# Two layers of graph attention: the last group finished in halves, norms moved to GpSimd, slots chosen anew

### What does this kernel compute?

```python
# layer 0
scores = einsum('bqhd,bkhd->bhqk', q, k) * scale + (adj + adj)
p = softmax(where(any(scores != 0, -1), scores, -inf)); p = nan_to_num(p)
x = layernorm(x + (einsum('bhqk,bkhd->bqhd', p, v) @ Wo.T + bo))
# layer 1
scores = einsum('bhqd,bhkd->bhqk', q, k) / sqrt(HD) + beta * adj
scores = where(adj > 0, scores, -9e15)
x = layernorm(x + einsum('bhqk,bhkd->bhqd', softmax(scores), v))
```

### Which lines change?

- `normalise_rows`: the four layer norms of the first graph in layer 1 go from VectorE (slots 44 to 47 of the last unit) to GpSimd, after its inverse deviation.
- The rows of the last group are finished half by half: half 0 (the first 256 query rows) has its own reciprocal at slot 44, its transposes ahead of the sum of the last wave, its residual on GpSimd, and its mean and shift ahead of half 1's. The row statistics are taken in two parts (256 and 128 columns) rather than three of 128.
- `WEIGH_AT` goes from (7, 11) to (8, 8), `LAST_WEIGH_AT` from (1, 6, 7) to (3, 7, 8): the sums of turned and of moved probabilities stand behind one another in one slot.
- Side jobs get other slots, and a product for k is no longer spread over two.

```diff
-PARTS = {"x": 1, "q": 1, "k": 2, "v": 1, "n": 1, "w": 1, "r": 1, "m": 1}
+PARTS = {"x": 1, "q": 1, "k": 1, "v": 1, "n": 1, "w": 1, "r": 1, "m": 1}
...
     (0, 0): [
-        ("v", "own", 0, 0), ("v", "own", 1, 4), ("v", "own", 2, 4), ("v", "own", 3, 6),
-        ("k", "own", 1, 7), ("q", "own", 1, 9), ("q", "own", 2, 14), ("k", "own", 2, 18),
...
+        ("v", "own", 0, 0), ("v", "own", 1, 0), ("v", "own", 2, 0), ("v", "own", 3, 1),
+        ("k", "own", 1, 5), ("q", "own", 1, 8), ("q", "own", 2, 13), ("k", "own", 2, 17),
...
     (1, 1): [
-        ("k", "own", 1, 2), ("q", "own", 1, 9), ("k", "own", 2, 14), ("q", "own", 2, 16),
-        ("n", "post", 0, 17), ("n", "post", 1, 21), ("n", "post", 2, 30), ("n", "post", 3, 30),
-        ("m", "own", 0, 41), ("m", "own", 1, 45)],
+        ("k", "own", 1, 2), ("q", "own", 1, 5), ("k", "own", 2, 13), ("n", "post", 0, 17),
+        ("q", "own", 2, 17), ("n", "post", 1, 22), ("n", "post", 2, 30), ("n", "post", 3, 30),
+        ("m", "own", 0, 45), ("m", "own", 1, 46)],
...
-BIAS_SLOTS = (38, 39, 46, 47)
-
-NORM_SLOT = (23, 36)
-
-NORMED_SLOT = (25, 44)
-
-WEIGH_AT = (7, 11)
+BIAS_SLOTS = (41, 43, 46, 47)
+
+NORM_SLOT = (23, 39)
+
+NORMED_SLOT = (25,)
+
+WEIGH_AT = (8, 8)
...
-LAST_WEIGH_AT = (1, 6, 7)
-
-LATE_AT = (40, 43, 47)
+LAST_WEIGH_AT = (3, 7, 8)
+
+LATE_AT = (40, 42, 47)
...
-DVE_LAG = 1
-
-LAST_ON_ACT = (33, 37, 38, 40, 42, 44, 45, 46, 47)
+DVE_LAG = 0
+
+LAST_ON_ACT = (33, 34, 36, 37, 38, 41, 44, 46, 47)
...
+            def normalise_rows(unit, c):
+
+                pool.wait_ge(rstd_out.sem, rstd_out.at(unit, 1))
+                rows = x_rows[:, unit.graph, c, :]
+                pool.tensor_scalar(rows, rows, mean_var[:, c, 0:1], rstd[:, c:c + 1],
+                                   ALU.subtract, ALU.mult).then_inc(normed.sem, 1)
...
                     invert_deviation(post, 1, slice(0, C))
+                    if post.layer:
+                        for c in range(C):
+                            normalise_rows(post, c)
...
                 pool.wait_ge(job_out["m"].sem, half + 1)
                 pool.tensor_tensor(rows[at], out_rows[at], rows[at], ALU.add).then_inc(summed_early.sem, 1)
+            at = (slice(None), slice(0, 2), slice(P * (G - 1), D))
+            pool.wait_ge(job_out["n"].sem, job_out["n"].at(LAST, 1))
+            pool.tensor_tensor(rows[at], out_rows[at], rows[at], ALU.add).then_inc(summed.sem, 1)
...
             units(unit)
+            side_job("n", LAST, 0, 0)
             weigh_late(LAST, C - 1)
-            for todo in last_jobs():
-                side_job(*todo, 0)
+            side_job("n", LAST, 1, 0)
...
+                    if is_last(own) and slot == SLOTS_OF_UNIT - C:
+                        invert(own, G - 1, G, 0)
...
-                        if 0 <= slot - NORMED_SLOT[post.layer] < C:
-                            layer_norm(post, slot - NORMED_SLOT[post.layer])
+                        if not post.layer and 0 <= slot - NORMED_SLOT[0] < C:
+                            layer_norm(post, slot - NORMED_SLOT[0])
...
-            invert(LAST, G - 1)
+            invert(LAST, G - 1, G, 1)
...
+            job("n", LAST, 0)
             for half in range(2):
-                dve.wait_ge(summed_early.sem, half + 1)
-                for c in range(2 * half, 2 * half + 2):
-                    last_stats(c, 0, G - 1)
-            for todo in last_jobs():
-                job(*todo)
-            for half in range(2):
-                add_last_residual(half)
-            for half in range(2):
-                dve.wait_ge(summed.sem, summed.at(LAST, half + 1))
-                for c in range(2 * half, 2 * half + 2):
-                    last_stats(c, G - 1, G)
-                layer_norm_mean(LAST, 2 * half, 2 * half + 2)
-            for half in range(2):
-                shift_rows(half)
+                early_stats(half)
+            last_stats(0)
+            layer_norm_mean(LAST, 0, 2)
+            job("n", LAST, 1)
+            add_last_residual()
+            last_stats(1)
+            shift_rows(0)
+            layer_norm_mean(LAST, 2, C)
+            shift_rows(1)
             layer_norm(LAST, C - 1, done=2)
```

More of the change, by code:

```diff
@@ L139, in column, with values_in @@
     return slice(None), unit.graph, 2 * half + c, slice(GH * g + h, GH * g + h + 1)
+def values_in(unit):
+    return any((kind, whose) == ("v", "own") for kind, whose, _, _ in SCHEDULES[unit.layer, unit.graph])
 def swapped_on_dve(unit, t):
@@ L240, in two_layer_graph_attention @@
         oT = sb("oT", [G, N])
-        stats = sb("stats", [C, G, 6])
+        stats = sb("stats", [C, 2, 6])
         mean_var = sb("mean_var", [C, 2])
@@ L354, in first_steps @@
             return [step if step in range(GH) else (step[0], Unit(0, 0), step[1]) for step in FIRST_STEPS]
-        def last_jobs():
-            return [("n", LAST, half) for half in range(2)]
         def weighed_at(slot, own, post, at):
@@ L401, in seats @@
             units(unit)
-            take("o", LAST, G + 2, slots_before[0] + 1)
-            for n, (kind, its_unit, i) in enumerate(last_jobs()):
-                take(kind, its_unit, i, slots_before[0] + 2 + n)
+            take("n", LAST, 0, slots_before[0] + 1)
+            take("o", LAST, G + 2, slots_before[0] + 2)
+            take("n", LAST, 1, slots_before[0] + 3)
             return taken
@@ L643, in unit @@
                 switching = nxt is not None and nxt.layer != own.layer
+                late_values = post is not None and not post.layer and values_in(own)
                 if post is None:
@@ L646, in unit @@
                         make_bias(own, c)
+                if values_in(own) and not late_values:
                     for g in range(2):
                         place_values(own, g)
-                place_values(own, 2)
+                if not late_values:
+                    place_values(own, 2)
                 if post is None:
@@ L656, in unit @@
                 elif post.layer == 0:
-                    pool.wait_ge(v_placed.sem, v_placed.at(own, G))
+                    pool.wait_ge(v_placed.sem, v_placed.at(own, 0 if late_values else G))
+                    if late_values and not own.layer:
+                        pool.wait_ge(job_out["x"].sem, job_out["x"].at(own, G))
                     find_live_rows(post)
@@ L660, in unit @@
                         spread_inverse(post, g)
+                    if late_values:
+                        for g in range(G):
+                            place_values(own, g)
                     if switching:
@@ L677, in unit @@
                         make_bias(nxt, c)
-                    place_values(nxt, 0)
-                    place_values(nxt, 1)
+                    if not values_in(nxt):
+                        place_values(nxt, 0)
+                        place_values(nxt, 1)
             pool.memset(ident[:], 0.0).then_inc(setup_pool.sem, 1)
@@ L925, in job @@
                         act.wait_ge(v_placed.sem, v_placed.at(unit, 0))
[L926 to L930, removed]
+                        spread_by = unit.before()
+                        if spread_by.layer or not values_in(unit):
+                            spread_by = spread_by.before()
+                        if spread_by.graph >= 0:
+                            act.wait_ge(job_ready["r"].sem, job_ready["r"].at(spread_by, G))
                     act.activation(v_new[:, i, :], ps_job[:, 0:D], ACT.Copy).then_inc(job_out["v"].sem, 1)
@@ L1061, in maxima, with invert @@
                                          minus_max[column(unit, t)]).then_inc(maxed.sem, 1)
-            def invert(unit, first=0, end=G):
-                at = (slice(None), unit.graph, slice(None), slice(GH * first, GH * end))
-                dve.wait_ge(expd.sem, expd.at(unit, GH * C * end))
+            def invert(unit, first=0, end=G, half=None):
+                chunks = slice(None) if half is None else slice(2 * half, 2 * half + 2)
+                at = (slice(None), unit.graph, chunks, slice(GH * first, GH * end))
+                dve.wait_ge(expd.sem, expd.at(unit, GH * C * end if half is None else 2 * GH * (2 * first + half + 1)))
                 if unit.layer and first == 0:
@@ L1115, in job @@
                 elif kind == "n" and is_last(unit):
-                    dve.wait_ge(inverted.sem, inverted.at(unit, 2))
+                    dve.wait_ge(inverted.sem, inverted.at(unit, 2 + i))
                     weigh_rows(i, G - 1, G, ps_job).then_inc(job_out["n"].sem, 1)
@@ L1138, in layer_norm_mean @@
             def layer_norm_mean(unit, first, end):
-                every_stat = C * (G - 1) + end if is_last(unit) else end
+                every_stat = C + end if is_last(unit) else end
                 dve.wait_ge(stats_out.sem, stats_out.at(unit, every_stat))
+                if is_last(unit):
+                    dve.wait_ge(normed.sem, normed.at(unit, 0))
                 carry_wait()
                 for c in range(first, end):
```

(17 more changed lines are left out.)

### Where does the old version spend its time?

How to read it: one execution, slowest core, us unless ns; L and a number is a source line. 1 busy time by engine, 2 the same in 40 slices (tenths; PEclk the granted TensorE clock), 3 DMA queues, 4 the chain that set the end, 5 groups by cost and what they waited for, 6 DMA issues and landing times.

```text
span 303.8 us, 6406 instructions; the slowest of 8 cores (295.9 to 303.8 us)
## 1 busy us (share of the span) xinstructions
PE 276.5 (91%) x2180; PEld 186.8 (61%) x2180; DVE 225.2 (74%) x588; ACT 227.4 (75%) x558; POOL 108.0 (36%) x88
## 2 busy tenths in 40 slices
PE   7889999499999989999999997997899999987880
PEld 7748765267667648747758655854667557544660
DVE  1287578465767695898577969799957968998693
ACT  3447799567978696388778979659868998897762
POOL 0383687111367231728533805012222400221031
PEclk9968999689999995997999999999999999999996
DMA  6982089767085067148223738206624709347022
GB/s 124 288 224 74 2 193 229 159 151 196 6 219 135 2 153 186 26 124 207 88 70 117 178 70 203 60 3 139 140 70 106 173 2 207 73 106 171 6 104 104
DMA packets 18687, 37.11 MB, mean 122 GB/s; under 512 B 4320, under 2 KB 10208, under 8 KB 18656
## 3 DMA queue, kind: packets, MB, share of 16 engines
q1 hardware_dynamic: 18656, 36.72, 49.6%
HBM read 12.06 MB, written 1.57 MB: 45 GB/s over the span
## 4 chain that ended last, share of the span: by engine, by line
PE 68%; DVE 8%; SPq 7%; DMA 6%; ACT 6%; issue 4%; POOL 0%; ACTq 0%; DVEq 0%
PE ps_work L710 28%; PE ps_s L817 15%; PE ps_work L825 10%; SPq L484 7%; PE ps_work L856 6%; PE ps_work L844 6%; DMA moved_probs<-swapped 4%; ACT minus_s L959 3%; DVE minus_s L1059 3%; DMA turned_probs<-in_x_turned_dram 2%; DVE swapped L1077 2%; ACT turned_probs L973 1%; DVE x_rows L1153 1%; PE ps_work L741 1%; DVE stats L1167 1%
## 5 line engine op out<-in xcount | busy, mean ns | idle before, releaser
L959 ACT ACTIVATE minus_s<-minus_s,minus_max 128x512 f32<-128x512 f32 x192 | 137.5, 718 | 34.8 <-DVE minus_max L1059 30.9
L1059 DVE CUSTOM_DVE_ANT_0 minus_s<-ps_s,bias 128x512 f32<-128x512 f32 x192 | 122.8, 685 | 51.4 <-PE ps_s L817 43.4
L825 PEld LDWEIGHTS ps_work<-ident,minus_s 128*128 128x128 f32 x416 | 47.6, 142 | 32.0 <-issue 21.4
L817 PE MATMUL ps_s<-k_sb,q_sb 32*128 32x512 f32 x384 | 65.1, 663 | 1.7 <-DVE minus_max L1059 0.9
L825 PE MATMUL ps_work<-ident,minus_s 128*128 128x128 f32 x416 | 61.2, 280 | 4.3 <-ACT minus_s L959 2.4
L973 ACT ACTIVATE turned_probs<-ps_work 128x512 f32<-128x512 f32 x92 | 53.8, 586 | 9.0 <-PE ps_work L825 8.9
L1077 DVE STREAM_TRANSPOSE swapped<-minus_s 128x512 f32<-128x512 f32 x88 | 57.6, 688 | 2.8 <-ACT minus_s L959 2.7
L959 ACT ACTIVATION_READ_ACCUMULATOR minus_s<-minus_s,minus_max 128x1 f32 x192 | 37.3, 194 | 0.0
L817 PEld LDWEIGHTS ps_s<-k_sb,q_sb 32*128 32x128 f32 x384 | 19.8, 189 | 20.8 <-issue 11.4
L856 PE MATMUL ps_work<-moved_probs,v_sb 128*32 128x256 f32 x352 | 23.0, 405 | 5.7 <-DMA moved_probs<-swapped 5.7
L582 POOL TENSOR_SCALAR bias<-raw 128x512 f32<-128x512 f32 x8 | 15.4, 1927 | 30.6 <-DMA raw<-in_adj_dram 17.0
(11 more groups left out here) (100 smaller groups left out, 341.9 us busy)
## 6 DMA issues: line engine op xcount, KB each, us to landing
moved_probs<-swapped SPq DMA_DIRECT2D x176, 128.0 KB, 2.4
raw<-in_adj_dram SPq DMA_DIRECT2D x7, 512.0 KB, 3.9
x_rows<-in_x_dram SPq DMA_DIRECT2D x2, 768.0 KB, 10.2
out_dram<-x_rows SPq DMA_DIRECT2D x8, 192.0 KB, 1.9
turned_probs<-in_x_turned_dram SPq DMA_DIRECT2D x3, 256.0 KB, 6.6
scratch<-in_x_turned_dram SPq DMA_DIRECT2D x1, 768.0 KB, 8.2
turned_probs<-in_L_gnn_Wv_dram SPq DMA_DIRECT2D x1, 576.0 KB, 9.8
x_rows<-in_L_gnn_Wo_dram SPq DMA_DIRECT2D x1, 576.0 KB, 8.1
```

What stands on the lines that cost most here:

```text
L817: pe.matmul(ps_s[:, t % GH, :], q_sb[rows, g, P * c:P * c + P], k_sb[rows, g, :], start=True, stop=True, tile_position=(HD * h, 0)).then_i ...
L825: mm = pe.transpose(to[:, P * kc:P * kc + P], probs[:, t // GH % HELD, t % GH, P * kc:P * kc + P], ident[:])
L959: act.activation(probs[:, t // GH % HELD, t % GH, :], minus_s[:, t // GH % HELD, t % GH, :], ACT.Exp, bias=minus_max[at], scale=-1.0, accu ...
L1059: dve.tensor_tensor_reduce(minus_s[:, t // GH % HELD, t % GH, :], ps_s[:, t % GH, :], bias[:, 2 * half + c, :], -1.0, BIG, ALU.add, ALU.mi ...
```

### How fast was the old version?

| what | before |
|---|---|
| time, median of 3 runs (lowest to highest) | 306.08 us (301.6 to 306.41) |
| the profiled execution: its time / span of its slowest core | 305.82 us / 303.8 us |
| spans of the 8 cores | 295.9 to 303.8 us |
| busy: TensorE (PE) / VectorE (DVE) / ScalarE (ACT) / GpSimd (POOL) | 276.5 / 225.2 / 227.4 / 108.0 us |
| chain that ended last, by engine | PE 68%, DVE 8%, DMA queue issue (SPq) 7%, DMA 6%, ACT 6% |

### What was predicted before the run?

The prediction took TensorE to bound the kernel, busy in 276.5 of 303.8 us. From 306 us it took off 3 (tail 2, last unit's wait about 1, other slots zero), giving 303 us, range 298.5 to 307.5.

### Faster or slower?

Faster: a run takes 3.5% less time than it did.

| what | before | after |
|---|---|---|
| time, median (lowest to highest), 4 runs each | 306.25 us (301.6 to 307.87) | 292.85 us (292.14 to 293.02) |
| ratio after to before, 95% interval | | 0.9651 [0.9603, 0.9698] |
| profiled execution: time / span of its slowest core | 305.82 / 303.8 us | 292.94 / 291.2 us |
| spans of the 8 cores: lowest, median, highest | 295.9, 299.1, 303.8 us | 289.2, 289.8, 291.2 us |

The change makes the kernel 3.5% faster. By the spans, 9.3 us of the slowest core's 12.6 us are won on the median core too; the other 3.3 us are won because the cores of the kernel after lie closer together.

A forecast was written before the change was run, and what follows sets the result against it.

The forecast's parts named there:

- TensorE bounds the kernel; what a new order can win is its idle time: Whole kernel: TensorE is busy 276.5 of 303.8 us with unchanged work, so only its idle time can be won.
- Other slots: zero on balance: Slot moves outside the tail and the waits for moved probabilities: they gain and lose nothing on balance, 0 us.
- Tail: 2 us: After 291 us, a VectorE chain: norms moved to GpSimd, earlier statistics and ScalarE's earlier norms save 2 us.
- a wait of the last group: Last unit: TensorE's wait for moved probabilities shrinks as the sum comes one slot later, recovering about 1 us.
- The wait of 3.7 us for moved probabilities, taken as unchanged: First group: the sum comes three slots earlier, but loads ahead of its DMAs start sooner, so TensorE's 3.7 us wait stays.
- The rival: Moved probabilities not there three slots earlier: four or five groups wait some 2 us each, giving 313 us; slower by over 2%: 0.07.

### Why was the prediction wrong?

The forecast was 303 us (298.5 to 307.5); the kernel takes 292.85. The direction was right, the size was not.

**The main cause of the outcome.** A wave is four slots, and TensorE issues scores once in a wave. The two sums over the values of a group (1.9 us of TensorE each) were moved from slots 7 and 11, in two different waves, into one wave (slot 8), away from the products in slots 4 to 7, and the side jobs got other slots. It takes both. With the new slots of the side jobs alone the kernel took 305.18 us (0.999 of before); with the rest of the change and the old slots 304.06 us (0.9936); with the new slots and the sums back at 7 and 11 it took 303.47 us (0.9947); with both 292.85 us (0.9651). In units two and three, which hold 7.1 of the median core's 9.3 us, that is 146.1 us with neither, 145.4 and 145.5 with one of them, 139.0 with both. What counts for the sums is how much TensorE work stands between one set of scores and the next: beyond what VectorE and ScalarE have to do in a wave (about 4.5 us on VectorE), those two run dry. With the sums at 7 and 11, two neighbouring waves of the third unit took 10.2 and 4.0 us, with both at 8 they took 6.8 and 5.7 us. Moving both sums one slot earlier, into the neighbouring wave that holds the products, cost 28 us (320.96 us), with 13.6 us between two sets of scores in the third unit, in which VectorE stood idle for 8.31 us; moving them two slots later within their own wave left units two and three at 140.1 us against 139.0, on the cores that kept their clock.

**"TensorE bounds the kernel; what a new order can win is its idle time" failed.** This is the step that broke the sum. The prediction took the 276.5 busy us as work that cannot shrink and looked for gains in the 27 us of idle time. The same 2180 matmuls were then busy for 267.4 us: 9.1 of the 12.6 us came out of busy time. An estimated 4.4 of them are work at the half clock (TensorE was busy there for 21.8 us on the slowest core before and for 13.1 after; half of the difference), though the clock explains little of the elapsed time: with the sums put back to 7 and 11, units two and three had 6.4 us at half clock against 3.4, worth an estimated 1.5 us at most, and took 6.2 us longer. Some 2 us are the two sums standing back to back, where their records overlap (46.7 us for all of them on the median core before, 44.7 after). The rest are waits that the records show as busy: a set of eight score matmuls takes 1.14 us when nothing holds it; spread by waits for VectorE to empty the banks, a set of eight covered 3.46 us without a gap. The sign lay on the page of before: ScalarE idle 34.8 us and VectorE 51.4 us ahead of their part of each wave, with TensorE at 91%. Three engines that wait for one another in turn mean that the order binds, not one engine's work. The Trainium skill, "Perfetto Trace Analysis", section "Identifying the Most-Contended Engine", says that matmul busy share is no good measure of how close a kernel is to its limit. The trace agrees: the share went from 91% to 92% while the span fell by 12.6 us.

**"Other slots: zero on balance" failed.** This was the term that should have carried the gain. On the median core units two and three went from 146.1 to 139.0 us. Part of it could have been had from the diff: with the sums at slots 7 and 11, those of the turned probabilities stand in waves with products (slots 4 to 7, 20 to 23, 36 to 39); with both at 8, two of their three waves in a unit, slots 8 to 11 and 24 to 27, are free of products in the new lists of the last three units. The old lists of units two and three leave these two waves nearly free too, so the sums' wave is not what the old slots spoil. With the moved sums and the old slots, unit two took 73.9 us against 67.7 and unit three 71.1 against 71.2; the longest wave of unit two, with the transposes of three jobs and a product at slots 32 to 34, took 10.3 us from scores to scores, while the longest of that unit in the kernel after took 8.7. Which of the moved jobs does it was not isolated.

**"Tail: 2 us" failed; that the last unit came out near the forecast was luck.** Forecast were 2 us for the tail and 1 us for a wait of the last group, and the last unit became 2.6 us shorter on the median core (71.9 to 69.3). But what follows the last exponential took 13.0 us before and 12.9 after; the gain lies in the last group's sixteen slots ahead of it, 20.4 us before and 17.9 after. With the new tail and the sums back at their old slots, those slots took 20.2 us, the tail 14.1 us and the last unit 73.0 us, so the rebuilt tail is no gain without the moved sums. (In this last group the sums do not share a slot: they went from slots 33 and 38 to 35 and 39.) The norms on GpSimd were sized too small: an estimated 4.4 us for four, measured 6.6 (1.65 us each); on the slowest core the first early sum could have started 0.6 us sooner without them.

**The wait of 3.7 us for moved probabilities, taken as unchanged, went away.** All waits of this kind fell from 5.7 to 0.2 us on the slowest core. With the old slots of the side jobs in the kernel after, up to 3.5 us of it came back; with the new slots alone none was left outside the last unit. So it is the earlier side jobs of the first unit that let the DMAs start sooner. The prediction had named this effect, set it against the sum's earlier slot and called the two even.

**The rival did not occur.** It had groups waiting 2 us each because the moved sum comes three slots earlier; the wait in all is 0.2 us.

**What stays open.** How the 3.3 us by which the cores moved closer together divide between the wait in the first unit (3.7 us on the slowest core of before, none to 1.8 us on the others) and different stretches at the half clock was not isolated. Nor was the new order run with the old tail, so what the tail's rebuilding is worth next to the moved sums is not known.

### What carries over to other kernels?

Where three engines pass tiles round in waves, don't only add up one engine's idle time: list the work of TensorE between the scores of one wave and those of the next, compare it with what the other engines have to do in a wave, and look for waves that go over. Moving a block to another slot and clearing that slot are one change; tried apart they each look worthless (0.999 and 0.9936 to 0.9947 here, 0.9651 together). A set of matmuls without a gap in the record can hold waits.

### What was not expected of the hardware?

- In the kernel before, the granted clock fell to 1.2 GHz on seven of the eight cores where TensorE stood idle 0.40 and, 0.63 us later, 1.08 us in the second unit; it stayed there 6.8 us on five of them and 3.4 us on two. Eleven matmuls without use, put into these two places, kept it at 2.4 GHz there on all of them. The kernel became no faster by it (0.9994 [0.9951, 1.0036]).
- With both sums at slot 10 in the kernel after, pairs of cores showed a clock that is neither 1.2 nor 2.4 GHz. Windows of core 0, ahead of it and in it:

```profile
50.00:56.00 6.00, 5.33 (x72) 3.08 (x76) 5.75 (x16) 6.00 (x17) 3.25 (x3) 1.00 0.79 205
60.00:100.00 40.00, 40.00 (x256) 27.80 (x256) 26.88 (x72) 31.46 (x80) 16.02 (x16) 0.81 0.52 128
```

The granted clock is 0.81 and TensorE is busy without a gap. Cores 0, 1, 4 and 5 had it for some 160 us, and their neighbours on the same die (cores 2, 3, 6 and 7) did not (0.97 to 0.98 in the mean).
